# A recommender tower on one core: when the embedding lookups are issued, and into how many buffers

### Which function is being tuned?

```python
e = jnp.stack([tbl_0[ids[:, 0]], ..., tbl_31[ids[:, 31]]], axis=1)   # (1024, 32, 32): b, field, d
prev, outs = e, []
for W in (filter_0, filter_1):                     # 32*32 -> 128, 32*128 -> 128
    z = jnp.einsum('bhd,bmd->bhmd', e, prev)
    z = z.reshape(b, h * m, d)
    cur = jax.nn.relu(jnp.einsum('bpd,pn->bnd', z, W[0]))
    prev = cur
    outs.append(cur)
z = jnp.sum(jnp.concatenate(outs, axis=1), axis=-1)          # (1024, 256)
h = jnp.concatenate([z, dense_ctx], axis=1)
h = jnp.maximum(h @ W_top1 + b_top1, 0.0)
h = jnp.maximum(h @ W_top2 + b_top2, 0.0)
y = h @ W_top3
```

### What was edited?

The rows get a third buffer, and tile t goes into buffer t mod 3. A table fixed ahead says at which step which lookup is issued: from the third tile on one to a step over all 32 steps, ending at the same step as before (the 20th of the tile ahead of it); the second tile's 32 are spread over the 24 steps from four steps before the first period on. The wait for the buffer is for the tile three back. The semaphore that counts landed lookups is split into one for even and one for odd tiles.

```diff
-LOOKUP_STEPS = (PER_TILE - 3) * STEPS
+EMB_BUFS = 3
+LAST_LOOKUP = (PER_TILE - 3) * STEPS - 1
+LOOKUPS = {}
+for tile in range(1, TILES):
+    for field in range(FIELDS):
+        at = (tile - 1) * PER_TILE * STEPS + LAST_LOOKUP - (FIELDS - 1 - field)
+        if tile == 1:
+            at = -STEPS + (LAST_LOOKUP + STEPS) * field // (FIELDS - 1)
+        LOOKUPS.setdefault(at, []).append((tile, field))
...
-        emb = sb("emb", [P, 2, FIELDS, DIM])
+        emb = sb("emb", [P, EMB_BUFS, FIELDS, DIM])
...
-        gathered = sem("gathered")
+        gathered = [sem("gathered_even"), sem("gathered_odd")]
...
             def gather(tile, field):
                 pool.indirect_dma_start(
-                    out=emb[:, tile % 2, field, :], out_offset=None, in_=tables[field],
+                    out=emb[:, tile % EMB_BUFS, field, :], out_offset=None, in_=tables[field],
...
-                ).then_inc(gathered, 16)
+                ).then_inc(gathered[tile % 2], 16)
...
-                    if more and gt == 0 and c == 0:
-
-                        if tile == 0:
+                    for tile, field in LOOKUPS.get(g * STEPS + c, []):
+
+                        if tile == 1 and field == 0:
                             pool.wait_ge(dense_t, 2)
                             pool.wait_ge(first_x_a, 3)
                             pool.wait_ge(first_x_v, 3)
-                        else:
-                            pool.wait_ge(ga_scaled, g * STEPS * A_BANKS)
-                            pool.wait_ge(added, g * STEPS * ACC_OPS)
-                    if more:
-                        start = FIELDS * (gt * STEPS + c) // LOOKUP_STEPS
-                        end = FIELDS * (gt * STEPS + c + 1) // LOOKUP_STEPS
-                        for field in range(start, min(end, FIELDS)):
-                            gather(tile + 1, field)
+                        if tile >= EMB_BUFS and field == 0:
+                            groups = (tile - EMB_BUFS + 1) * PER_TILE
+                            pool.wait_ge(ga_scaled, groups * STEPS * A_BANKS)
+                            pool.wait_ge(added, groups * STEPS * ACC_OPS)
+                        gather(tile, field)
                     if 0 <= step < ALL_STEPS:
                         add_first(step)
```

More of the change, by code:

```diff
@@ L158, in dlrm_tower @@
         wt2_sb = z[:, 0, 2:4, :].rearrange("p a (b n) -> p (a b) n", n=HID2)
-        h1 = [emb[:, :, :, :].rearrange("p t f d -> p (t f d)").rearrange("p (o b) -> p o b", b=HALF),
+        h1 = [emb[:, 0:2, :, :].rearrange("p t f d -> p (t f d)").rearrange("p (o b) -> p o b", b=HALF),
               z[:, 0, :, :]]
@@ L248, in scalar_of @@
             d, tile = step % DIM, step // DIM
-            return emb[:, tile % 2, slot * HPB + j, d:d + 1]
+            return emb[:, tile % EMB_BUFS, slot * HPB + j, d:d + 1]
         def ring(step, slot):
@@ L357, in _ @@
                 gather(0, field)
-            pool.wait_ge(gathered, FIELDS * 16)
+            pool.wait_ge(gathered[0], FIELDS * 16)
             for steps in (slice(STEPS, 2 * STEPS), slice(2 * STEPS, DIM)):
@@ L361, in _ @@
             for g in range(-1, GROUPS):
-                tile, gt = max(g, 0) // PER_TILE, g % PER_TILE
-                more = g >= 0 and tile + 1 < TILES
                 for c in range(STEPS):
@@ L396, in copy_xe @@
             def copy_xe(tile):
-                act.wait_ge(gathered, (tile + 1) * FIELDS * 16)
+                act.wait_ge(gathered[tile % 2], (tile // 2 + 1) * FIELDS * 16)
                 act.wait_ge(xt_made, tile * PER_TILE - 1)
                 for steps in (slice(0, STEPS), slice(STEPS, DIM)):
-                    act.activation(xe[:, steps, :], emb[:, tile % 2, :, steps].rearrange("p f d -> p d f"), ACT.Copy)\
+                    act.activation(xe[:, steps, :], emb[:, tile % EMB_BUFS, :, steps].rearrange("p f d -> p d f"), ACT.Copy)\
                         .then_inc(xe_ready, 1)
@@ L489, in copy_first @@
                     .then_inc(first_x_a, 1)
-            act.wait_ge(gathered, FIELDS * 16)
+            act.wait_ge(gathered[0], FIELDS * 16)
             copy_first(0)
@@ L666, in _ @@
             dve.wait_ge(dense_t, 2)
-            dve.wait_ge(gathered, FIELDS * 16)
+            dve.wait_ge(gathered[0], FIELDS * 16)
             dve.tensor_copy(emb[:, 1, 0:FIELDS // 2, 0:STEPS], emb[:, 0, 0:FIELDS // 2, 0:STEPS]).then_inc(rows_wrapped, 1)
```

### What did one profiled run look like?

The page is one execution under the profiler, slowest core; times in us unless marked ns, Lnnn a source line. Parts: engine busy times, 40 slices in busy tenths (PEclk is TensorE's granted clock), DMA queues, the critical chain, the costliest instruction groups (busy, mean ns, idle before and its releaser), DMA issues.

```text
span 1781.0 us, 27137 instructions
## 1 busy us (share of the span) xinstructions
PE 1706.3 (96%) x6935; PEld 1294.4 (73%) x6935; DVE 1544.7 (87%) x4013; ACT 1482.6 (83%) x5364; POOL 1372.0 (77%) x1091
## 2 busy tenths in 40 slices
PE   0799999999999999999999999999999999999987
PEld 0577777777777777777777777777777777777765
DVE  2489898998999899899988989899998889989895
ACT  1588888888888888888888888888988888888873
POOL 7499967988688976999679986899769996666630
PEclk9999999999999999999999999999999999999988
DMA  4222221121122211222212211222122121111100
GB/s 101 76 71 62 65 73 62 60 76 64 60 68 70 64 64 72 65 63 70 69 61 66 76 63 60 69 76 62 61 72 67 58 72 67 57 65 72 38 1 1
DMA packets 78480, 113.18 MB, mean 64 GB/s; under 512 B 8802, under 2 KB 30626, under 8 KB 78323
## 3 DMA queue, kind: packets, MB, share of 16 engines
q1 hardware_dynamic: 70131, 107.23, 17.0%
q0 software_dynamic: 8192, 4.21, 2.4%
HBM read 103.16 MB, written 8.26 MB: 63 GB/s over the span
## 4 chain that ended last, share of the span: by engine, by line
PE 79%; DVE 7%; POOL 6%; issue 4%; ACT 4%; DMA 0%; DVEq 0%; POOLq 0%; ACTq 0%
PE g_ps L735 22%; PE g_ps L736 22%; PE g_ps L737 22%; PE c_ps L720 11%; DVE run L559 4%; POOL emb L322 3%; DVE run L567 2%; ACT scaled L429 2%; ACT g_ps L438 1%; POOL z L343 1%; POOL scaled L336 1%; POOL scaled L330 1%; PE c_ps L713 1%; POOL z_far L348 0%; PE xt_ps L705 0%
## 5 line engine op out<-in xcount | busy, mean ns | idle before, releaser
L735 PE MATMUL g_ps<-w_hi,p_hi 128*128 128x512 f32 x2048 | 913.8, 446 | 12.6 <-DVE run L559 5.0
L429 ACT ACTIVATE scaled<-g_ps,emb 128x128 f32<-128x128 f32 x3072 | 886.6, 416 | 46.6 <-PE g_ps L737 45.6
L737 PE MATMUL g_ps<-w_hi,p_lo 128*128 128x512 f32 x2048 | 804.1, 393 | 0.0
L736 PE MATMUL g_ps<-w_lo,p_hi 128*128 128x512 f32 x2048 | 803.6, 392 | 0.0
L438 ACT ACTIVATE g_ps<-g_ps,emb 128x128 f32<-128x128 f32 x2048 | 590.0, 385 | 168.8 <-PE g_ps L737 168.5
L559 DVE SCALAR_TENSOR_TENSOR run<-g_ps,emb,run 128x128 f32<-128x128 f32 x2048 | 575.9, 343 | 58.2 <-PE g_ps L737 20.7
L735 PEld LDWEIGHTS g_ps<-w_hi,p_hi 128*128 128x128 f32 x2048 | 385.9, 188 | 171.1 <-issue 59.5
L336 POOL TENSOR_TENSOR scaled<-scaled 128x512 f32<-128x512 f32 x256 | 345.0, 1348 | 190.9 <-ACT scaled L429 171.7
L736 PEld LDWEIGHTS g_ps<-w_lo,p_hi 128*128 128x128 f32 x2048 | 386.0, 188 | 130.8 <-issue 60.6
L567 DVE TENSOR_TENSOR run<-g_ps,run 128x512 f32<-128x512 f32 x512 | 352.2, 688 | 109.1 <-ACT g_ps L438 87.8
L737 PEld LDWEIGHTS g_ps<-w_hi,p_lo 128*128 128x128 f32 x2048 | 385.4, 188 | 84.3
(11 more groups left out here) (92 smaller groups left out, 435.6 us busy)
## 6 DMA issues: line engine op xcount, KB each, us to landing
z<-x_rows SPq DMA_DIRECT2D x252, 256.0 KB
x_here<-x_rows SPq DMA_DIRECT2D x63, 256.0 KB
z_far<-x_rows SPq DMA_DIRECT2D x63, 192.0 KB
x_rows<-xt SPq DMA_DIRECT2D x126, 64.0 KB
emb<-tbl,ids_sb POOLq DMA_INDIRECT x256
z<-W_top SPq DMA_DIRECT2D x2, 512.0 KB, 5.7
z<-w_a SPq DMA_DIRECT2D x1, 256.0 KB
z<-w_b SPq DMA_DIRECT2D x1, 192.0 KB
```

Source lines behind the costliest of these rows:

```text
L429: last = act.activation(scaled[:, step % SCALED_BUFS, (at * HPB + j) * N2:(at * HPB + j + 1) * N2], ring(step, slot)[:, j * N2:(j + 1) * N ...
L735: pe.matmul(to, hi, w_hi, start=True, stop=False)
L736: pe.matmul(to, hi, w_lo, start=False, stop=False)
L737: pe.matmul(to, lo, w_hi, start=False, stop=True).then_inc(ready, 1)
```

### What were the times without the change?

| | |
|---|---|
| time, median of 3 runs | 1781.24 us (1780.3 to 1783.62) |
| the profiled execution | 1782.76 us, span 1781.0 us |
| TensorE busy | 1706.3 us (96%) |
| VectorE busy | 1544.7 us (87%) |
| ScalarE busy | 1482.6 us (83%) |
| GpSimd busy | 1372.0 us (77%) |
| granted TensorE clock, mean | 0.993 of full speed |

### Did it help?

The edit cost 2.9% of the run time.

The changed kernel takes 1833.78 us (median of 4 runs, 1832.26 to 1837.35) against 1782.43 us for the kernel before: a ratio of 1.0291, 95% interval 1.0278 to 1.0304. It is slower by some 51 us, where 1774 us, some 7 us faster, had been forecast. The profiled span is 1832.7 us against 1781.0; the mean granted clock is 0.993 in both.

A forecast was written before the change was run, and what follows sets the result against it. The prediction took TensorE to set the pace for most of the kernel, with a full GpSimd causing the excess: 1781.2 - 8.9 + 1.3 = 1773.6 us, taken as 1774 us, between 1770 and 1780.

The forecast's parts named there:

- Lookups in five of eight periods fill GpSimd's time: GpSimd, before the change: six or seven lookups a period fill its row of work, 26.6 us in the period read.
- spreading them gives it some 2 us a period: GpSimd with four lookups a period: two fewer, 1.3 us each, leave 24 us, near 2 us under TensorE's 25.9.
- TensorE returns to its 25.9 us a period: TensorE sets the pace: 25.9 us per four-step period, from 207.0 us between once-a-tile copies, 634.32 to 1255.31.
- The 8.9 us that some tiles took over that pace before: Intervals of 418.9 us (two tiles) and 211.0 us (one) exceed TensorE's pace by 4.9 + 4.0 us; blamed on GpSimd.
- Spreading is worth some 8 us: Whole kernel: removing the 8.9 us excess and adding 1.3 us at the start takes 1781.2 us to 1773.6 us.
- The second tile's early lookups cost 1.3 us at the start: Start: six second-tile lookups precede the first full period, one between first sums where TensorE waits for GpSimd; about 1.3 us.
- The other side: Excess comes from elsewhere, and early lookups delay first row transfers some 2 us: 1783 us; slower by over 0.2%: 0.05.

### Why the forecast of a gain was wrong

**The main cause.** Four times a period VectorE runs a sum that reads only SBUF: three joins of the period's running sums (`run`) and a subtraction on `z_far`. These sums and the sums and products of GpSimd wait for each other. With one lookup ahead of each step's first sum on GpSimd (`add_first`), that sum comes up just when VectorE starts its own. VectorE waits for it twice in nearly every period, and once more for the second sum (`add_second`). The four sums of VectorE take 6.44 us a period instead of 4.25 (means of 48 periods), VectorE becomes the limit, and the period grows from 26.08 to 27.06 us; 48 periods of 0.98 us more are 47 of the 51 us. With the same lookups issued behind that sum instead of ahead of it the kernel took 1785.0 us; with the lookup put still further ahead, before the product, 1853.9 us; with only VectorE's sums moved by a slot and GpSimd's program left alone, 1795.6 us. The third buffer by itself has no part in it: with it alone the kernel took 1782.6 us, a ratio of 0.9993 (0.9981 to 1.0004).

The point on the trace is that VectorE's sums with a PSUM operand are never drawn out: one ran beside a sum of GpSimd in its usual 0.68 us, and none of that size took over 0.70 us in any of the eight traces, while after the change the SBUF-only ones took 1.58 to 2.05 us where they met GpSimd's. The page "SBUF — State Buffer" of the Trainium skill says in its section "Who interferes with whom" that a VectorE instruction with two SBUF inputs contends with a GpSimd instruction that reads SBUF, and one with at most one SBUF input, outside the two-port modes, does not. The trace agrees, with 1.87 us against 0.68 for the subtraction on `z_far`. The section "SBUF: two separate sides" of the same page of the Trainium skill gives the shared ports to whichever starts first. The trace agrees where GpSimd had stood idle: a subtraction that began 0.38 us ahead of GpSimd's sum ran in 0.68 us, and GpSimd's sum took 1.46 instead of 1.30. Directly behind a lookup it differs, by the recorded starts: a sum of VectorE recorded 0.19 us ahead of GpSimd's, in the tail of a lookup, waited for it all the same, and the measurement decides.

Point by point:

- *Lookups in five of eight periods fill GpSimd's time, and spreading them gives it some 2 us a period.* This held, and the gain was larger. In the periods with five to seven lookups GpSimd stood idle 1.6 us of 26.2 before (mean of 31 periods), and after the change, with one to four, 5.7 us of 27.1 (mean of 49), some 1 us of it only because the period got longer. Its wait for ScalarE ahead of its second sum rose from 171.7 to 308.5 us in all. But part of what filled the period before was itself waiting for VectorE. In the one period that the forecast read, between 1338.60 and 1365.22 us, one product took 2.34 us, where another took 1.30, since a join of VectorE had begun 0.03 us ahead of it:

```profile
1353.88 1.21 DVE L573 TENSOR_TENSOR run<-run 128x1024 f32<-128x1024 f32 x1
...
1353.91 2.34 POOL L343 TENSOR_TENSOR z<-x_here,z 128x512 f32<-128x512 f32 x1
...
1361.34 1.30 POOL L343 TENSOR_TENSOR z<-x_here,z 128x512 f32<-128x512 f32 x1
```

- *So its sums are no longer late, TensorE returns to its 25.9 us a period, and 8.9 us are gained.* This is the step that failed. VectorE's work was taken as fixed, and the only way from GpSimd to the time was how late its results come. The other way, through the moment at which its sums begin, was left out of the sum, and it is worth +47 us. VectorE's four sums were already at 4.25 us a period before, against 3.25 us where none of them is held (0.68, 1.21, 0.68, 0.68), which the spread of the second join alone, from 0.68 to 2.40 us in the trace before, could have told.
- *The 8.9 us that some tiles took over that pace before come from a full GpSimd.* Only in part. In the two tiles with 4.9 us of the excess the chain that ended last holds no work of GpSimd, but VectorE with 16% (0.4% in the three tiles at the pace), and in their longest period, 28.17 us at 330.70, VectorE's four sums took 7.70 us: there VectorE was held, too. In the tile with the other 4.0 us GpSimd holds 32% of the chain, and the four sums of its longest period, 27.32 us at 1372.88, took 3.49 us. This is read from one trace; what each part is worth wasn't tried.
- *Spreading is worth some 8 us.* This much is to be had, but not with the lookups in this place: with the four lookups of a period in pairs in its last two steps the kernel took 1773.9 us, a ratio of 0.9945 (0.9924 to 0.9966), at 25.80 us a period. Spreading was right, the spot in the step was wrong. That this kernel lands on the 1774 us of the forecast is in part luck: there, too, the time turned on which sums meet, which the forecast did not consider (with the pairs in the first two steps the kernel took 1808.5 us).
- *The second tile's early lookups cost 1.3 us at the start.* TensorE's waits between 60 and 104 us grew from 7.3 to 8.3 us (one trace each), so 1.0 us: about right.
- *The other side was named as an excess of other origin, such as VectorE's own stretches, and late first transfers, 1783 us.* The excess did have another origin in part, as the point on the 8.9 us says, but that could only have left the time where it was. The 51 us came from neither: TensorE's first waits grew by 1.0 us only.

### What carries over to other kernels?

Before work is moved on GpSimd, list the VectorE instructions that read SBUF alone, and look at the spread of their durations: here a minimum of 0.68 us beside a maximum of over 2 us was the sign that they meet GpSimd's sums, and moves of GpSimd's work changed how often. Free time on GpSimd is not a gain if the sum after it begins at a bad moment. In a loop in which every engine waits for the next the same meeting came back in nearly every period, so that 1 us lost in a period was lost some fifty times. Try the place within the step (ahead of or behind the sum, singly or in pairs): a few lines each, and 80 us between the best and the worst here.

### What did the runs show of the hardware that was not expected?

- Which engine waits turned on what GpSimd was doing. Where a sum of GpSimd came directly behind a lookup and began while a SBUF-only sum of VectorE ran, VectorE waited for the whole of it in 173 of 186 cases in the eight traces (100 to 1700 us), though its own sum was recorded first (mostly by 0.02 to 0.19 us for the subtraction and the second join after the change, which were held up by 1.2 to 1.4 us). Where GpSimd had stood idle when VectorE's sum began, VectorE waited in none of 189 cases, and GpSimd's sum or product was drawn out in 188 of them.
- A lookup did not hold VectorE; VectorE drew out the lookup. With the lookups in pairs in the last two steps, a join that began within a lookup with another lookup next ran in 0.68 us, and two sums that began 0.34 and 0.10 us ahead of a lookup ran in 0.73 and 0.68 us, while these lookups took 1.26 and 1.40 us instead of 0.99.
- The meeting repeats almost unchanged from period to period: the subtraction on `z_far` had a median of 1.87 us after the change, next to a largest of 1.90 and a smallest of 0.68.
- The third join has another form once a tile, which reads a single SBUF tensor, and it was held as well: 1.21 us in the mean after the change against 0.66 before. The section "Who interferes with whom" of the page "SBUF — State Buffer" of the Trainium skill counts that operation (`tensor_scalar`) among those that can contend with GpSimd in a two-port mode, and the trace agrees.
